# Attention stage: three gate weight tiles summed beside each token tile instead of four, sixteen behind the last, 30 parked gate tiles

## The diff under test

`NAB` goes from 4 to 3, so that 48 gate tiles are summed beside the 16 token tiles. The other 16 (`NAT` = 48 to 63) are loaded and summed behind the last token tile, ahead of the gate threshold. The last two x1 stores are issued among these loads, as are the first value tiles. 30 gate tiles are parked instead of 28, and the value threshold is taken at job 28 instead of 27; the lists of value and out weight transfers are derived from these numbers. The waits for all x1 stores move from the start of the jobs to job 1, ahead of the write to `park`.

```diff
-NA = 28
-NVA = 27
+NA = 30
+NVA = 28
...
-NAB = 4
+NAB = 3
+NAT = NT * NAB
...
-            if s >= 1:
+            if 1 <= s < NT - 1:
                 store_x1(s - 1)
-        store_x1(NT - 1)
...
-        e.wait_ge(p_y, NT)
-        e.wait_ge(v_xq, NT)
-        e.wait_ge(p_xt, NT)
-        for i in range(2):
-            e.wait_ge(st_x1[i], 16 * (NT // 2))
-        for q in VAL_AT[0]:
-            load_vs(q)
+        for j in range(NAT, NH):
+            load_pa(j)
+            if j in (NAT + 4, NAT + 8):
+                store_x1(NT - 3 + (j - NAT) // 4)
+            if j == NAT + 10:
+                e.wait_ge(v_xq, NT)
+                load_vs(0)
+            if j == NAT + 13:
+                load_vs(1)
+        e.wait_ge(g_x1, NT)
+        load_vs(2)
         for j in range(NWS, 7):
             load_w(j)
...
-        e.wait_ge(st_x1[1], 16 * (NT // 2))
-        e.wait_ge(st_x1[0], 16 * (NT // 2))
         e.memset(hmax[:, :], 0.0)
...
+                if j == 1:
+                    e.wait_ge(st_x1[0], 16 * (NT // 2))
+                    e.wait_ge(st_x1[1], 16 * (NT // 2))
                 e.tensor_tensor(sg[b][:, :], ps[:, :], srow[:, :],
                                 ALU.mult).then_inc(v_ev, 1)
...
             rstd(col(C_T + 6 + s % 2), var).then_inc(a_rs, 1)
+        for j in range(NAT, NH):
+            sum_gw(j)
```

## The program it belongs to

```python
def bit_linear(x, w, b):
    gamma_x = clip(max(abs(x), -1), 1e-5)
    x_q = clip(round(x * 127 / gamma_x), -128, 127) / (127 / gamma_x)
    gamma_w = clip(mean(abs(w)), 1e-5)          # over the whole matrix
    w_q = clip(round(w / gamma_w), -1, 1) * gamma_w
    return x_q @ w_q.T + b

# x: 16384 tokens x 2048; hidden width 8192
state = butterfly(x @ W_b_rank @ W_b_state)      # eight 2x2 levels
x = layernorm(x + state @ W_c_rank @ W_c_model + D_vec * x)
gate, val = silu(bit_linear(x, gate_w, gate_b)), bit_linear(x, val_w, val_b)
x = layernorm(x + bit_linear(gate * val, out_w, out_b))
```

## Where the time went without the edit

| | |
|---|---|
| median time of 3 runs | 3068.3 us (3059.11 to 3423.63) |
| profiled execution, span of its slowest core | 3069.0 us |
| spans of the 8 cores | 3031.7 to 3069.0 us |
| TensorE matmul busy | 2843.7 us (93%) |
| VectorE busy | 1473.5 us (48%) |
| ScalarE busy | 1264.6 us (41%) |
| DMA | 809.85 MB, mean 264 GB/s |
| first weight job starts (slowest core) | 366.52 us |
| first job behind the value threshold starts (slowest core) | 752.77 us |

### One profiled run, no edit

The page is one execution under the profiler, slowest core; times in us unless marked ns, Lnnn a source line. Parts: engine busy times, 40 slices in busy tenths (PEclk is TensorE's granted clock), DMA queues, the critical chain, the costliest instruction groups (busy, mean ns, idle before and its releaser), DMA issues.

```text
span 3069.0 us, 32770 instructions; the slowest of 8 cores (3031.7 to 3069.0 us)
## 1 busy us (share of the span) xinstructions
PE 2843.7 (93%) x12748; PEld 1295.4 (42%) x12748; DVE 1473.5 (48%) x1178; ACT 1264.6 (41%) x1126; POOL 72.5 (2%) x20
## 2 busy tenths in 40 slices
PE   6788699998999999999999998999779889989998
PEld 2444344443444444444444443444324334434443
DVE  4455422222445444444587867887554634334101
ACT  3666466665454444444344444544322322122101
POOL 0222100000000000000000000000000000000000
PEclk8777599999999999999999999999989989999999
DMA  7999799999777777777698888995878898697754
GB/s 241 319 319 310 238 304 320 326 322 303 229 248 248 246 263 249 249 259 237 205 321 289 291 271 272 314 295 190 247 247 254 247 308 278 208 292 234 224 188 151
DMA packets 238664, 809.85 MB, mean 264 GB/s; under 512 B 14128, under 2 KB 129136, under 8 KB 166128
## 3 DMA queue, kind: packets, MB, share of 16 engines
q1 hardware_dynamic: 203696, 740.65, 74.6%
q10 hardware_dynamic: 34816, 67.12, 7.1%
HBM read 648.33 MB, written 159.38 MB: 263 GB/s over the span
## 4 chain that ended last, share of the span: by engine, by line
PE 60%; DMA 23%; DVE 7%; DVEq 4%; issue 3%; ACT 1%; SPq 1%; POOL 0%; ACTq 0%; POOLq 0%
PE pA L670 19%; PE pB L670 19%; PE pA L706 9%; PE pB L706 8%; DMA wst<-h_scr 5%; DMA wst<-gw 3%; DMA park<-sg_scr 2%; DMA hb<-vw 2%; DMA os<-ow 2%; DMA sg_scr<-park 2%; DMA sg_scr<-sg 2%; DMA os<-oq_scr 2%; DMA os<-vw 2%; PE pB L563 2%; DVEq L876 1%
## 5 line engine op out<-in xcount | busy, mean ns | idle before, releaser
L670 PE MATMUL pA<-X,wq 128*128 128x512 bf16 x4096 | 895.8, 379 | 14.5 <-DVE sg L919 8.7
L670 PE MATMUL pB<-X,wq 128*128 128x512 bf16 x4096 | 899.6, 380 | 9.5 <-DVE sg L919 8.8
L670 PEld LDWEIGHTS pA<-X,wq 128*128 128x128 bf16 x4096 | 400.6, 98 | 499.5 <-issue 18.3
L670 PEld LDWEIGHTS pB<-X,wq 128*128 128x128 bf16 x4096 | 401.7, 98 | 496.3 <-issue 17.1
L706 PE MATMUL pB<-os,hq 128*128 128x512 fp8e4 x1216 | 279.0, 390 | 40.3 <-ACT hq L1196 22.2
L1196 ACT ACTIVATE hq<-wst 128x512 f16<-128x512 int32 x256 | 146.8, 621 | 378.9 <-DVE wst L1010 375.7
L706 PE MATMUL pA<-os,hq 128*128 128x512 fp8e4 x1184 | 268.2, 387 | 25.4 <-ACT hq L1196 17.2
L1235 ACT ACTIVATE habs<-hb 128x2048 f32<-128x2048 f32 x63 | 120.2, 1908 | 388.3 <-DVE hmax L894 216.2
L1159 ACT ACTIVATE wst<-wst,cols 128x2048 int32<-128x2048 f32 x128 | 254.0, 1987 | 19.6 <-DVEq L834 17.7
L1010 DVE TENSOR_TENSOR wst<-wst,park 128x1024 int32<-128x1024 f32 x128 | 154.8, 1224 | 207.3 <-DMA wst<-h_scr 206.0
L1172 ACT ACTIVATE os<-os,cols 128x2048 int32<-128x2048 f32 x64 | 128.0, 2002 | 269.2 <-DMA os<-ow 269.2
(11 more groups left out here) (138 smaller groups left out, 1789.2 us busy)
## 6 DMA issues: line engine op xcount, KB each, us to landing
os<-ow SPq DMA_DIRECT2D x128, 1024.0 KB, 10.8
wst<-gw SPq DMA_DIRECT2D x124, 1024.0 KB, 12.8
os<-oq_scr SPq DMA_DIRECT2D x75, 1024.0 KB, 8.2
wst<-vw SPq DMA_DIRECT2D x64, 1024.0 KB, 9.5
h_scr<-hb SPq DMA_DIRECT2D x64, 1024.0 KB, 11.4
wst<-h_scr ACTq DMA_DIRECT2D x128, 512.0 KB, 7.8
owb<-oq_scr SPq DMA_DIRECT2D x37, 1024.0 KB, 8.0
os<-vw SPq DMA_DIRECT2D x32, 1024.0 KB, 16.8
```

The lines of the kernel that those rows point to most:

```text
L670: mm = e.matmul(ps[:, n * 512:(n + 1) * 512], wq[j % NWQ][:, k, :], X[:, k, n * 512:(n + 1) * 512], start=(k == 0), stop=(k == NK - 1))
```

## Forecast, written ahead of the run

The token loop was taken as paced by compute, the deferred tiles behind it by transfers at 3.24 us each. Terms: +26 (gate threshold) - 13 (value threshold) = +13 us on 3068.3; forecast 3080 us, range 3046 to 3096.

## Timing with the edit

The kernel now needs 1.8% more time.

The changed kernel took 3164.4 us in the median of 4 runs (3115.94 to 3219.0), the kernel before 3066.6 us in these (3059.11 to 3423.63). In both lists some runs have one die at a lower clock; without them the ratio is 1.0182, with a 95% interval of 1.0147 to 1.0217: about 56 us slower. In the profiled executions the slowest cores differ by 45 us (3114.4 against 3069.0), the medians of the eight cores by 47 (3100.8 against 3053.7). DMA rose from 809.85 to 814.04 MB, the two more parked tiles out and back.

What follows compares the result with a forecast made beforehand.

Steps and rivals of the forecast that it cites:

- the token loop: Attention stage, per pair of token tiles: transfers fall to 32.4 us, compute stays 38.45; about 3 us gained over the loop.
- the value threshold: Gate jobs around job 27: 14.8 us lost to late value tiles; a later threshold and early value tiles remove about 13.
- the tail in front of the gate threshold: Behind the token loop: deferred tiles, stores and a value tile take 55 us, so the threshold comes 26 us later.
- Later stages I count as unchanged.: Everything after the gate jobs' value threshold: no change in time, counted as zero in the sum.

## Review

### Why the prediction was right and wrong

The forecast was 3080 us, +13, with 3096 as the upper end; the change costs 1.8%, about 56 us. The direction was right. Of the terms, the token loop and the value threshold came near, the tail in front of the gate threshold was 8 us too small, and the later jobs, where 29 us were lost, were counted as zero.

**Right: the token loop is paced by compute.** It was said that 10.5 instead of 12.6 MB per pair of token tiles would leave the 38.45 us of TensorE and VectorE work alone and idle the queues. The pair took 38.25 us, at a DMA share of 0.84 instead of 1.00. Two limits lay on top of each other, so taking one away moved almost nothing: the last token tile left PSUM (the matmuls' accumulators) 6.6 us earlier, where 3 us had been forecast for the whole loop.

**Right in kind, small in size: the deferred gate tiles.** The threshold was put 26 us later; it came 34 us later on the slowest cores, 32 in the median (job 0). The count was fourteen gate tiles, two x1 stores and one value tile behind 333 us, 17 transfers of 3.24 us, with 3 us off for the shorter loop: the sums were to end at 385 us, and they ended at 394.5. All three value tiles were in the queues before the last gate tile landed. 61 us from 333 to 394 at 324 GB/s move 18.8 transfers, and 14 + 2 + 3 is 19. The two more transfers are 6.5 us, and the 3 us of the shorter loop did not reach the threshold. With the stores and value tiles asked for only at the tail's end, the last gate sum started 13.8 us earlier. The sixteen deferred tiles alone, with 28 parked tiles and the value threshold at job 27 as before, cost +33 us and put job 0 34 us later.

**Right in size, less in its reason: the value threshold.** 13 us were to come back, 11.4 did. Two reasons were given: one more job ahead of the threshold, and two value tiles loaded early. With the early value tiles and the threshold at job 27, jobs 0 to 31 took 441.4 us against 440.6 before. With the threshold at job 28 and no early value tiles they took 433.2 us, and on the same chip a kernel with both (the changed kernel with the loads of parked tiles moved forward) took 433.3. So the early value tiles added nothing to see; the later threshold, with the value loads spread over one job more, carries the gain.

**Wrong: "Later stages I count as unchanged."** That is the step that failed, 29 of the 56 us. VectorE rounds the out weights in these jobs, and the results that were parked in DRAM are read back in triples of jobs (gate, value, value), one tile for each. 30 parked tiles instead of 28 move two things. The triples of jobs that read a parked tile back now last to job 119 instead of 111, while the rounding of out weights starts at job 80 instead of 78 and must end at the same job, so 64 out weight tiles fall on 43 jobs instead of 45. With nothing but 30 parked tiles and the threshold at job 28 put into the kernel before, jobs 77 to 126 lost 27.7 us; with the deferred gate tiles alone, 5.5, which is within what the cores of one trace differ.

The mechanism can be estimated from the durations in the trace: a PSUM read takes VectorE 2.29 us, a weight tile 1.22, a value job 2.35 for the product and 2.28 for the maximum, an out weight tile 1.22 + 2 x 1.224 = 3.67. A triple is 3 x 3.51 + 2 x 4.63 = 19.8 us, plus 4.47 out weight tiles (3 x 64/43) = 16.4, together 36.2 us of its 41.4. Before, with 4.27 tiles, it was 35.5. The 5 to 6 us that are left are taken by the wait for the parked tile: 71.0 us in 11 waits before, 6.5 each, and 88.3 in 13 now, 6.8 each. Work and wait come to 42.0 us before and 43.0 now, both above 41.4. A gate and value pair without a parked tile needs 22.6 of 27.6 us and has no such wait, so there VectorE catches up. Before, this began at job 112; now it begins at job 120, almost where the rounding ends. The sum per triple is an estimate: it leaves out VectorE's waits for scaled out weight tiles (27.3 us in the stretch). The runs bear it out from two sides. With the old density, 64 tiles over 45 jobs, 18.0 us came back. With the parked tile asked for ahead of the weight and out weight loads its wait fell from 88.3 to 2.9 us and 34.6 us came back, although triples, density and VectorE's work were those of the changed kernel; 49 us of waiting turned up at the out weight tiles instead, so it is the sum of both waits that fell, by 36.6 us. So hardly any loss is left in this stage without the late load (7 us above 13.81 a job instead of 41), and more triples and denser rounding are what made it grow: SyncE issues in program order and stood up to 20.5 us at a time for an out weight buffer, with the parked tile's load behind it, which the delayed VectorE had to free.

The profile page of the kernel before held the sign: VectorE at 60 to 80% in that stretch, where it is at 40 to 50% in the slices before, and TensorE waiting for it (8.8 and 8.7 us over the whole run). The prediction looked for the change only where the diff edits code, and not at what the constants NA and NVA move.

**The main causes of the measured outcome**: sixteen gate tiles moved from a loop where their transfers were free into a tail where TensorE waits for them, +32 us (that part of the change alone: +33 us); and parked tiles that are read back for eight jobs longer, under a denser rounding, by loads that are asked for late, +29 us (with 30 parked tiles and the later threshold alone: +28 us in that stretch); against them -11 us at the value threshold. Of the 29 us some 21 are more waiting of TensorE for VectorE (29.8 us in the median core, 8.4 before), and the rest is the lower clock behind these waits. What stays open is the exact split of the 29 us between more triples and denser rounding: the run with the old density also shifts where each out weight tile falls. The 8 us between the sum of the stages (48) and the ratio (56) belong to no stage: of the executions that the ratio rests on, the profiled one of the kernel before is the longest of three (3068.3 us) and that of the changed kernel the shorter of two (3115.94 against 3126.62), and these two differ by 48 us.

### What to carry to other kernels

Work hidden in a loop is free up to the loop's other limit: before deferring it, compare the loop's compute cadence with its transfer cadence, because where they are equal, less traffic only idles the queues and the deferred part is paid nearly in full, together with everything that is issued among it (13.8 us here for five transfers of 3.24). When a constant feeds derived schedules, list every stage that it moves and check each busy engine there: here VectorE had 5 to 6 us left in 41 and stood waiting for more than that, and two constants made this last eight jobs longer. In a program that one engine issues in order, a load that is needed soonest should stand ahead of loads that may block on a buffer.

### What was not expected of the hardware

The kernel before took about 3065 us beside the changed kernel and about 3087 us beside the experiments; whether that is the chip is not shown, since the first chip is not on record. The last stage, which the change and the experiments leave alone, took 903 and 905 us in the first two traces and 913 to 914 in the other five; the stretch that TensorE bounds, jobs 31 to 77, did not differ (635.5 to 636.3 us in all seven). And the 13.81 us of a job, 64 matmuls of 512 columns, 216 ns each, held on all eight cores at once, with a granted clock of 1.00 on each from 820 to 1480 us of the changed kernel: in this execution it is not lowered by the other cores working. And a wait of TensorE costs about four tenths more than its length here: behind 29 us of waits in jobs 77 to 126 the clock stood at half for 24 us, which is 12 us of work.
